# Gram matmuls in blocks of 64 samples, and a new order for ids, z and the gather list in a DLRM tower

### What is the reference?

```python
e = jnp.stack([tbl_0[ids[:, 0]], ..., tbl_25[ids[:, 25]]], axis=1)          # 2048 x 26 x 128
combined = jnp.concatenate([dense[:, None, :], e], axis=1)                  # 2048 x 27 x 128
interactions = jnp.einsum('bfd,bgd->bfg', combined, combined)               # a 27 x 27 gram per sample
z = jnp.concatenate([dense, interactions[:, iu, ju]], axis=1)               # 128 + 351
h = jnp.concatenate([z, dense], axis=1)
h = jnp.maximum(h @ W_top1 + b_top1, 0.0)                                   # 607 -> 512
h = jnp.maximum(h @ W_top2 + b_top2, 0.0)                                   # 512 -> 256
y = h @ W_top3
```

### What was edited?

A gram half is executed as two blocks of 64 samples instead of four pieces of 32, at new places in TensorE's stream. The ids of a turn are loaded in parts of 1, 3, 3 and 3 tables instead of 3, 3, 3 and 1; the first part of the next turn is asked for before the z write, the second between the two halves of the z reads. A gram copy moves ahead of the split of z, and another from behind one-hot 8 to behind one-hot 7. The list of the gathers' row numbers is loaded in two pieces: that of the first two halves first, the rest behind the fourth table.

```diff
-    PARTS = [(k, min(k + IDS_PART, NS)) for k in range(0, NS, IDS_PART)]
+    PARTS = [(max(k - IDS_PART, 0), k) for k in range(1, NS + 1, IDS_PART)]
...
-            sp.dma_start(idx[:, :, :], idx_in_order).then_inc(idx_in, DMA)
+            sp.dma_start(idx[:, 0:2, :], idx_in_order[:, 0:2, :]).then_inc(idx_in[0], DMA)
...
+                if k == 3:
+                    sp.dma_start(idx[:, 2:HALVES, :], idx_in_order[:, 2:HALVES, :]).then_inc(idx_in[1], DMA)
...
-                write_z(i - 1)
                 if i < LAST:
                     load_ids(i + 1, 0)
+                write_z(i - 1)
+                read_z(i - 1, runs[:len(runs) // 2])
+                if i < LAST:
                     load_ids(i + 1, 1)
-                read_z(i - 1)
+                read_z(i - 1, runs[len(runs) // 2:])
...
                         if k == 5:
                             copy_gram(2 * i - 1, 0)
-                        if k == 8:
+                        if k == 7:
                             copy_gram(2 * i - 1, 1)
...
+                copy_gram(2 * i, 0)
                 if i:
                     split_z(i - 1)
-                copy_gram(2 * i, 0)
...
-            def grams(h, b, piece):
+            def grams(h, b):
...
-                for q in range(piece * PIECE, (piece + 1) * PIECE):
+                for q in range(HQ):
                     for j in range(NJ):
...
                     if i and k == 1:
-                        grams(2 * i - 2, 1, 0)
+                        grams(2 * i - 2, 1)
                     select(i, k)
-                    if i and k == 1:
-                        grams(2 * i - 2, 1, 1)
...
                     if i and k == 3:
-                        grams(2 * i - 1, 0, 0)
+                        grams(2 * i - 1, 0)
...
+                    if i and k == 5:
+                        grams(2 * i - 1, 1)
                     if 5 <= k < 9:
                         turn_rows(2 * i, k - 5)
-                    if i and 4 <= k < 7:
-                        grams(2 * i - 1, (k - 3) // 2, (k - 3) % 2)
...
-                grams(2 * i, 0, 0)
                 turn_rows(2 * i + 1, 0)
                 if i >= 2:
                     layer2(i - 2, 1)
-                grams(2 * i, 0, 1)
+                grams(2 * i, 0)
                 turn_rows(2 * i + 1, 1)
...
-            grams(2 * LAST + 1, 0, 0)
-            grams(2 * LAST + 1, 0, 1)
-            grams(2 * LAST + 1, 1, 0)
-            grams(2 * LAST + 1, 1, 1)
+            grams(2 * LAST + 1, 0)
             layer1(LAST - 1, 3)
+            grams(2 * LAST + 1, 1)
```

More of the change, by code:

```diff
@@ L59, in build_dlrm @@
     HQ = QUAD // 2
-    PIECE = HQ // 2
     ZC = -(-NPAIR // P)
@@ L158, in build_dlrm @@
         small_in = sem("small_in")
-        idx_in = sem("idx_in")
+        idx_in = [sem(f"idx_in{s}") for s in range(2)]
         stage_in = [sem(f"stage_in{s}") for s in range(STAGES)]
@@ L241, in load_ids @@
                 pi, pn = (i, n - 2) if n >= 2 else (i - 1, NPART - 2 + n)
-                sp.wait_ge(onehot_ready, unit(pi, PARTS[pn][1], 0))
+                if pi:
+                    sp.wait_ge(onehot_ready, unit(pi, PARTS[pn][1], 0))
+                else:
+                    sp.wait_ge(onehot_ready, unit(0, (7, NS)[n], 0))
                 sp.dma_start(ids_sb[:, n % 2, 0:k1 - k0, :],
@@ L270, in write_z, with read_z @@
                 sp.dma_start(z_dram[:, :, :], gram_turn).then_inc(z_out, DMA)
-            def read_z(i):
+            def read_z(i, some):
                 sp.wait_ge(z_out, (i + 1) * DMA)
@@ L277, in read_z @@
                     sp.wait_ge(lo_ready, JOBS)
-                for e0, n, c, p0 in runs:
+                for e0, n, c, p0 in some:
                     sp.dma_start(z_sb[p0:p0 + n, c, :].rearrange("p (j q) -> p j q", j=NJ),
@@ L327, in _ @@
                     load_weight(0, P, w1[0:D, :], NS + 1)
+                load_ids(i, 3)
+                if i == 1:
                     load_weight(1, P, w1[D + NPAIR:D + NPAIR + D, :], NS + 2)
                     load_weight(2, P, w2_rows[:, 0:UNIT], NS + 3)
-                for n in range(3, NPART):
-                    load_ids(i, n)
-                if i == 1:
                     load_weight(0, P, w2_rows[:, UNIT:2 * UNIT], NS + ZC + 1)
-                write_z(i - 1)
                 if i < LAST:
                     load_ids(i + 1, 0)
+                write_z(i - 1)
+                read_z(i - 1, runs[:len(runs) // 2])
+                if i < LAST:
                     load_ids(i + 1, 1)
-                read_z(i - 1)
+                read_z(i - 1, runs[len(runs) // 2:])
                 if i < LAST:
@@ L359, in _ @@
                              base=0, channel_multiplier=1).then_inc(ident_ready, 1)
-            gp.wait_ge(idx_in, DMA)
             for h in range(HALVES):
+                if h % 2 == 0 and h < 4:
+                    gp.wait_ge(idx_in[h // 2], DMA)
                 for g in range(groups(h)):
@@ L528, in make_onehot @@
             def make_onehot(i, k):
-                n = k // IDS_PART
+                n, at = k // IDS_PART, k % IDS_PART
                 if i == 0:
                     dve.wait_ge(ids_one[k % (2 * IDS_PART)], (k // (2 * IDS_PART) + 1) * DMA)
-                elif k % IDS_PART == 0:
-                    dve.wait_ge(ids_in[n % 2], ((i - 1) * (NPART // 2) + n // 2 + 1) * DMA)
+                else:
+                    n = (k + 2) // IDS_PART
+                    at = k - PARTS[n][0]
+                    if at == 0:
+                        dve.wait_ge(ids_in[n % 2], ((i - 1) * (NPART // 2) + n // 2 + 1) * DMA)
                 for h in range(2):
@@ L540, in make_onehot @@
                         r = h * (VC[k] // 2) + c
-                        ins = dve.tensor_scalar(onehot[:, (c0 + c) % RING, :], ids_sb[0:VP, n % 2, k % IDS_PART, :],
+                        ins = dve.tensor_scalar(onehot[:, (c0 + c) % RING, :], ids_sb[0:VP, n % 2, at, :],
                                                 row_ids_f[:, int(k == NS - 1), r:r + 1], None, ALU.is_equal)
@@ L704, in turn_rows @@
                 mm.then_inc(turned, 1)
-            def grams(h, b, piece):
-                if b == 0 and piece == 0:
+            def grams(h, b):
+                if b == 0:
                     pe.wait_ge(turned_copied, h * GROUPS + groups(h))
@@ L710, in grams @@
                     pe.wait_ge(selected_copied, (h // 2 + 1) * NS)
-                if h and piece == 0:
+                if h:
                     pe.wait_ge(gram_copied, 2 * h + b - 1)
                 s = h % SLOTS
-                for q in range(piece * PIECE, (piece + 1) * PIECE):
+                for q in range(HQ):
                     for j in range(NJ):
@@ L719, in grams @@
                                        tile_position=(0, j * QUAD))
-                if piece == 1:
-                    mm.then_inc(gram_ready, 1)
+                mm.then_inc(gram_ready, 1)
             def layer1(i, u):
@@ L800, in turn @@
                     layer1(i - 1, 0)
-                    grams(2 * i, 1, 0)
+                    grams(2 * i, 1)
                     turn_rows(2 * i + 1, 2)
                     layer1(i - 1, 1)
-                    grams(2 * i, 1, 1)
                     layer1(i - 1, 2)
```

### Where does the old version spend its time?

How to read it: one execution, slowest core, us unless ns; L and a number is a source line. 1 busy time by engine, 2 the same in 40 slices (tenths; PEclk the granted TensorE clock), 3 DMA queues, 4 the chain that set the end, 5 groups by cost and what they waited for, 6 DMA issues and landing times.

```text
span 359.6 us, 14584 instructions
## 1 busy us (share of the span) xinstructions
PE 325.3 (90%) x6336; PEld 304.4 (85%) x6336; DVE 266.3 (74%) x783; ACT 176.4 (49%) x280; POOL 247.9 (69%) x264
## 2 busy tenths in 40 slices
PE   0866799987999999999999999999999999997696
PEld 0856688876999999998999999998999999997585
DVE  3999978995988669867888678876985789712331
ACT  2555546372425645465445653564447453464214
POOL 4777777777777777777777777777777777775000
PEclk9999999996999999999999999999999999998999
DMA  8999533465422833273334632283326532441230
GB/s 192 265 256 243 150 107 120 128 203 157 114 74 95 227 81 98 67 244 104 102 72 160 188 98 71 66 249 95 94 71 209 139 97 67 145 100 48 67 80 0
DMA packets 33741, 46.26 MB, mean 129 GB/s; under 512 B 20300, under 2 KB 23628, under 8 KB 33677
## 3 DMA queue, kind: packets, MB, share of 16 engines
q1 hardware_dynamic: 24420, 27.49, 26.6%
q0 software_dynamic: 8192, 16.79, 17.6%
q10 hardware_dynamic: 1065, 1.04, 0.9%
HBM read 38.21 MB, written 7.09 MB: 126 GB/s over the span
## 4 chain that ended last, share of the span: by engine, by line
PE 70%; DVE 17%; DMA 5%; issue 4%; SPq 2%; ACT 1%; DVEq 0%
PE select_ps L688 34%; DVE onehot L541 12%; PE gram_ps L717 12%; PE mlp_ps L732 8%; PE turn_ps L702 7%; PE mlp_ps L744 4%; PE mlp_ps L734 3%; DVE tab_lo L514 2%; DMA ids_sb<-in_ids_cols 2%; SPq L279 1%; DMA z_dram<-gram_sb 1%; DMA half_dram<-gram_sb 1%; DMA late<-z_dram 1%; PE gram_ps L832 1%; DVE gram_sb L553 1%
## 5 line engine op out<-in xcount | busy, mean ns | idle before, releaser
L366 POOL DMA_INDIRECT rows_sb<-in_tbl,idx x256 | 247.0, 965 | 81.3 <-issue 76.6
L541 DVE TENSOR_SCALAR onehot<-ids_sb,row_ids_f 125x256 fp32r<-125x256 int32 x640 | 199.8, 383 | 19.7 <-DMA ids_sb<-in_ids_cols 13.9
L688 PE MATMUL select_ps<-onehot,tab_hi 125*128 125x256 f32 x640 | 166.7, 297 | 20.7 <-DVE tab_lo L514 10.8
L688 PE MATMUL select_ps<-onehot,tab_lo 125*128 125x256 f32 x640 | 159.8, 286 | 0.0
L688 PEld LDWEIGHTS select_ps<-onehot,tab_hi 125*128 125x128 f32 x640 | 124.5, 194 | 26.5 <-issue 21.4
L688 PEld LDWEIGHTS select_ps<-onehot,tab_lo 125*128 125x128 f32 x640 | 124.8, 195 | 0.0
L404 ACT COPY xt<-turn_ps 128x512 f32<-128x512 f32 (+1 forms) x65 | 79.5, 1227 | 28.8 <-PE turn_ps L702 25.6
L393 ACT COPY xt<-select_ps 128x256 f32<-128x256 f32 x50 | 33.8, 695 | 55.5 <-PE select_ps L688 44.9
L717 PEld LDWEIGHTS gram_ps<-xt 128*27 128x27 f32 x4096 | 43.8, 105 | 19.5 <-issue 10.8
L717 PE MATMUL gram_ps<-xt 128*27 128x27 f32 x4096 | 52.6, 193 | 8.0 <-issue 4.2
L702 PE MATMUL turn_ps<-ident,rows_sb 128*128 128x128 f32 x256 | 40.7, 282 | 0.0
(11 more groups left out here) (81 smaller groups left out, 272.8 us busy)
## 6 DMA issues: line engine op xcount, KB each, us to landing
ids_sb<-in_ids_cols SPq DMA_DIRECT2D x21, 384.0 KB
z_dram<-gram_sb SPq DMA_DIRECT2D x7, 864.0 KB, 4.4
rows_sb<-in_tbl,idx POOLq DMA_INDIRECT x256, 2.5
xt<-in_tbl SPq DMA_DIRECT2D x7, 448.0 KB
late<-z_dram SPq DMA_DIRECT2D x84, 26.0 KB
ids_sb<-in_ids_cols SPq DMA_DIRECT2D x17, 128.0 KB, 7.7
x_sb<-in_dense_t SPq DMA_DIRECT2D x8, 128.0 KB
late<-in_w SPq DMA_DIRECT2D x4, 256.0 KB
```

Source lines behind the costliest of these rows:

```text
L366: gp.indirect_dma_start(out=rows_sb[:, h % 2, f, :], out_offset=None, in_=gathered_tables[f], in_offset=bass.IndirectOffsetOnAxis(ap=idx[: ...
L541: ins = dve.tensor_scalar(onehot[:, (c0 + c) % RING, :], ids_sb[0:VP, n % 2, k % IDS_PART, :], row_ids_f[:, int(k == NS - 1), r:r + 1], No ...
L688: mm = pe.matmul(select_ps[:, s % 2, 0:COLS], tab[:, VAT[k] + r, :], onehot[:, (c0 + c) % RING, :], start=(r == 0 and tab is tab_hi), stop ...
```

### What were the times without the change?

| what | value |
| --- | --- |
| time, median of 3 (lowest to highest) | 361.62 us (359.09 to 362.75) |
| profiled execution: time, span | 361.37 us, 359.6 us |
| busy: TensorE, VectorE, GpSimd, ScalarE | 90%, 74%, 69%, 49% |
| TensorE busy from 167.4 to 206.7 us, one turn | 39.23 of 39.30 us |
| TensorE's largest waits: first low table parts; one-hots | 10.8 us; 9.2 us in 10 waits |
| TensorE waits for z in the last turn | 1.9 us |
| one z write, median from issue to landing | 4.4 us |
| one load of ids of 128 KB, the same | 7.7 us |
| one gather, the same | 2.5 us |

### What happened to the run time?

New time over old: 1.0083, so slower.

The changed kernel takes 365.13 us (median of 19 runs, 361.99 to 367.62) where the kernel before takes 362.27 us (19 runs, 359.09 to 366.62): ratio 1.0083, 95% interval 1.0053 to 1.0112. It is slower by 0.8%; 357.3 us was forecast. The profiled execution of the changed kernel took 362.36 us, near the low end of its runs, with a span of 360.6 us against 359.6 us before. So the traces show where time goes, and the medians say how much it is. The two traces also differ in the clock that TensorE was granted: it was at half of its full speed (1.2 instead of 2.4 GHz) for 10.2 us of the trace before (6.8 us from 84.1 us on, 3.4 us from 326.4 us on), but for only 3.4 us of the changed one.

The account below looks back on a forecast made before the run. TensorE was taken as the bound from about 86 to 325 us, with GpSimd's gathers limiting the gain: last rows turned about 4.0 us earlier plus 0.3 us in the tail, together 4.3 us, giving 357.3 us, range 355.2 to 360.4.

Parts of the forecast that it names:

- a block of 128 passes is then 1.20 us: Gram blocks on TensorE: 9.4 ns a pass; with entry and 0.19 us exit 1.46 us, against 1.72 us for two pieces.
- the forecast of 1.0 us a turn: TensorE's turns: four merges of gram pieces save about 1.0 us a turn, some 6 us over six turns.
- The rival: Longer blocks: instruction stream runs dry once a turn, costing 11.6 us against 6 saved, about 367 us; slower by over 1%: 0.07.
- The gather bound: GpSimd's 256 back-to-back gathers: last rows land at 331.5 us, turned at 334.24 us, leaving only 2.8 us of slack.
- The early start of the gathers: Start of the kernel: a short first piece of the gather list lets GpSimd start perhaps 1.2 us earlier.
- z in the last turn: Last turn: the earlier gram copy and z write should remove the 1.9 us for which TensorE waits for z.
- The end of the kernel: In the 25 us tail, four pieces with a 1.94 us stall become two blocks around a layer, worth perhaps 0.3 us.

### Why was the prediction wrong?

**The main cause: long runs of gram passes stop.** A gram half in one block is 128 passes on end, and such a run breaks off: in the changed kernel 29 of 32 blocks have at least one step of 0.10 to 0.42 us between two passes, 55 in all, where 39 of the 61 runs before had none. From its first pass to the next work a block took 1.82 us on the mean of four turns, where two pieces of 64 passes took 1.51 us. Over these turns the time from each gram pass to the next pass, added up, rose from 24.10 to 29.06 us, while all else fell by 2.4 us; both were at full clock. Cutting 28 of the 32 blocks again into two halves around one select or layer, all else left as changed, turned 365.13 us (ratio to before 1.0083, 1.0053 to 1.0112) into 359.56 us (ratio 0.993, 0.9907 to 0.9954), and the short steps from 55 to 25. In the old order of loads the same cut turned 366.51 us (1.0138, 1.0067 to 1.021) into 361.81 us (0.9977, 0.9941 to 1.0013). What the cut changes beside the length of a run is the place of its first half.

**The step that failed: "a block of 128 passes is then 1.20 us".** That price, 9.4 ns a pass, came from the only long run in the trace before, 205 passes in 1.93 us at the end. That run stood behind a wait of 1.63 us. So does the one block of the changed kernel that ran clean there, 128 passes in 1.28 us. The DMA engines were also quieter there, 17% busy against 31% to 34% at two blocks in mid-turn; which of the two matters is not shown. In mid-turn TensorE comes straight from other passes, and the same block costs 1.82 us instead of the 1.27 us (entry included) that were forecast. The saving outside the grams was real, 2.4 us in four turns or 0.6 us a turn; the forecast of 1.0 us a turn left out that gram passes take 1.2 us a turn more, so a turn became 0.6 us longer.

**The rival was named, and its form was off.** The prediction called the instruction stream running dry, "once in each of six turns" for 1.94 us, the strongest way to the other side, at 367 us. There are two kinds of stop. The long ones, 0.5 to 2.6 us, are waits for the next piece of TensorE's instructions, which come in transfers of 16 KB: they stand a multiple of about 126 passes apart, and 64 transposes more at the start of the stream moved all of those inside grams by half that distance. There are few of them (four in the grams of the changed kernel behind 80 us, two before). The short ones are what the blocks added. They come only after 43 passes or more in both kernels, and 128 passes had none behind a wait of 1.63 us or, with the blocks cut in two, of 0.66 us. This may point to instructions that are queued ahead and used up, but no run here shows it, and moving the instructions by half a piece left 60 of them. What they wait for stays open.

The Trainium skill ("Runtime: NRT & Kernel Launch", Instruction fetch mechanics) says that instructions come in blocks of 16 KiB, 256 of them, by a DMA queue of the sequencer's own, the next one while the present one is executed. The trace agrees on the size: 50 transfers, 0.82 MB. The same section of the Trainium skill says that this is hidden behind the dispatch; here it isn't, with stops of up to 2.55 us.

**The gather bound was right, but never reached.** GpSimd issues its 256 gathers almost back to back, and the prediction took that for the wall, at 357.3 us. With the blocks the rows were turned later than before, at 335.29 us, so the wall did not count. With the blocks cut in two it did: TensorE waited three times, 2.8 us in all, for gathered rows, and the profiled execution took 358.43 us. The wall is a pace, too: from 5.08 to 328.96 us a gather starts every 1.27 us, so the 32 of a turn take 40.6 us (an estimate from these rows), more than TensorE's own turn of 39.2 us. What TensorE gains beyond its slack is lost again to the gathers.

**The early start of the gathers was worth nothing.** The estimate was 1.2 us; the first gather came 0.96 us earlier (4.12 instead of 5.08 us), and the last 0.85 us later (329.81 instead of 328.96 us). GpSimd waited no longer, but its 256 issuing instructions took 972 instead of 965 ns each, 1.8 us in all; why is open.

**z in the last turn: 0.4 us instead of 1.9.** TensorE still waited 1.5 us for z. VectorE's own wait for z fell from 21.7 to 0.2 us, but its waits for grams and for ScalarE's results of the first layer rose from 39.0 to 61.8 us, and its busy share stayed at 74%. The new order became time only with the blocks cut in two: 359.56 us, and 361.81 us in the old order. Under TensorE's old stream the new order was slower, 364.69 us (1.0071, 1.0036 to 1.0107), as slow as the whole change; so the costs of the blocks and of the new order do not add up, and why is open. In that profile three stalls of 0.93 to 1.24 us stand where a transfer of instructions began 2.2 to 2.4 us before the pass that stalled was executed (2.6 to 4.3 us before the same pass in the kernel before, where none stalled). One of these transfers began at 205.53 us, when the DMA engines had been 82% to 110% busy for 2 us. With the stream moved by half a piece these three are gone and the time is 365.72 us, so they are not the whole cost.

**The end of the kernel: no gain.** Two blocks with a layer between them took 337.52 to 342.22 us, 4.7 us, where the four pieces on end took 4.5 us. The 1.94 us stall shrank to 0.40 us, and the layer between cost what that gave.

**The granted clock is a small part at most.** In the trace before, TensorE fell to half its clock (1.2 instead of 2.4 GHz) at 84.1 us, during a stall of 2.31 us, and at 326.4 us, after a wait of 1.9 us for z; in the changed kernel's only at 84.1 us, after a stall of 2.10 us. With the blocks cut in two, where its longest stall inside grams was 1.0 us, the clock was full to the end. Over the runs for which it is on record, its mean was 0.991 of full speed (median) both before and with the change, so it does not explain the 0.8%. With the cut blocks it was 0.997. Among 25 runs of the kernel before, 0.01 less goes with about 1.8 us more (a straight line through them), so some 1 us of the 5.6 us between whole and cut blocks may be the clock's; this is an estimate.

### What carries over to other kernels?

Price a long run of short passes from a run that stands in the same place in the stream: one that follows a wait can look a quarter cheaper than the same run in the middle of work. Merging pieces to save exits did not pay here at 128 passes of 10 ns, where nearly every run broke off; of the pieces of 64 most ran through. Spacing with a select or a layer that must be executed anyway made breaks rare again (25 steps instead of 55). A gain on one engine needs slack in what feeds it: before, the last rows had landed only 2.8 us ahead of their turning (an estimate from the last gather's start, 328.96 us, and its 2.5 us). Where TensorE is full, look for stalls at equal distances in the instruction count, and for bursts of loads ahead of them. And compare the granted clock of two traces before their spans.

### What did the runs show of the hardware that was not expected?

- A run of gram passes goes without a step of 0.10 to 0.42 us for its first 43 passes in both the kernel before and the changed one, and 128 or 205 passes go without one behind a wait of 1.63 us (128 also behind 0.66 us, with the blocks cut in two; all of these stand near the end of the kernel, where the DMA engines were about 20% busy; behind 0.41 us, at the changed kernel's first block, they do not); in mid-turn a run of 128 has about two.
- TensorE's instructions come in 50 transfers of 16 KB. At the stalls inside grams the changed kernel goes on 2.2 to 2.6 us after the transfer has begun (2.31 and 2.23 us for the two longest); in the other runs it is up to 3.1 us. Such stalls stand at the ends of pieces of about 126 passes with their weight loads, and moved with these ends.
- With the old stream in the new order of loads, three transfers of instructions began so late that passes which ran through in the kernel before stood for 0.93 to 1.24 us. Ahead of one of them the DMA engines had been 82% to 110% busy for 2 us; that this was the cause is not shown.
- Starting the gathers 0.96 us earlier left the last one 0.85 us later: the mean issuing instruction took 972 instead of 965 ns.
- At half clock the passes of a select stood 0.21 us apart, at full clock 0.12 us (changed kernel, before and after 87.5 us).
